# Count matrix of a graph network: GpSimd takes every fourth addition of two chains from VectorE

## The chip, the cores and the metric

The kernel runs on one core of one Trainium2 chip. The metric is device time in microseconds of one execution. Before the change the median of three runs is 2590.03 us (2588.35 to 2592.22).

## The reference

A graph has 3125 nodes with 96 features each and 50000 edges, sorted by destination `dst`. Four blocks follow each other, each with a residual and a layer norm. The part that this change touches prepares the first block, sixteen steps of propagation over the graph:

```python
loop = jnp.arange(N, dtype=edge_index.dtype)
row = jnp.concatenate([edge_index[0], loop])
col = jnp.concatenate([edge_index[1], loop])
norm = (deg_inv_sqrt[row] * deg_inv_sqrt[col])[:, None]
h = x
for _ in range(K):
    h_neighbors = jax.ops.segment_sum(norm * h[row], col, num_segments=N)
    h = (1.0 - ALPHA) * h_neighbors + ALPHA * x
```

`K` is 16, `ALPHA` is 0.1, and `deg` is the number of edges that end in a node, its own loop included. The second block gathers and sums over the same edges, the third does so with a weight for each edge, the fourth takes a maximum over them.

## The kernel before

The sums over edges are made as dense products. The kernel counts, for each pair of source and destination, how many edges join them, in a matrix `at` that stays in SBUF: 128 partitions (the source within a block of 128) by 25 blocks of sources by 3200 destinations, float16. Sixteen steps of the first block (`appnp`) and the second block then multiply by it on TensorE.

Four stages matter here, with a barrier of all engines between them. `prepare` computes degrees and tables. `build_counts` fills `at`. `appnp` adds the loops to `at` on GpSimd (L648, 25 tensor_tensors, one for each block of the diagonal), splits the scaled features into `parts` on VectorE and ScalarE (L710, L690, L715), and runs the products on TensorE (L616). Its product for a block of destinations waits for that block's loop (L804) and, in the first step, for the parts (L806); VectorE takes each product up (L740, L743) and makes the next parts (L750, L752).

`build_counts` works in slots. A slot is 128 edges that fall into one window of 8 destinations (`W`). For each slot TensorE multiplies two one-hot tables, `oneplace` (place of the source in its block) and `onekey` (block of the source and destination within the window), and gets 128 by 200 counts in PSUM (L606). VectorE makes the tables for eight slots at a time, a chunk: two tensor_tensor comparisons (L561) into a ring of three. ScalarE copies two slots at a time out of PSUM.

The first 392 slots (`NW`) have a window of their own, and ScalarE copies them straight into `at` (L534). Where a window holds more edges than one slot takes, up to 392 further slots (`MORE`) follow. ScalarE copies those into `counts`, a ring of eight pairs (L541), and VectorE adds each to the window that it belongs to: 25 runs of 8 columns of `at` (L585). Which window that is stands in a table in SBUF, `m.off`, and comes into a register by a load (L579) of eight entries at a time.

These additions go in two chains, `x` = 0 and 1 (`CHAINS`), one for the first half of the added slots and one for the second, so that two neighbouring additions never touch the same window. Within a chain each addition may fall on the same window as the one before it. So addition `j` of a chain waits until the semaphore `added[x]` stands at `j`, and counts it up by one. There are 196 steps `j` (`STEP`) with one addition of each chain. Every four steps (`LANES`) VectorE first makes the one-hots of the chunk that is two ahead of the one it adds (`LEAD`), then four steps of additions; four steps with their one-hots are called a round below. The chunk numbers end at 97, `CHUNKS` less one. The order on each engine is that in which the code is written.

GpSimd clears the spare columns of `at` at the head of `build_counts` (L516) and does nothing else in that stage.

Of the kernel before, what the change touches and what calls it, by code (L numbers as in the profile page):

```python
# [25 lines left out]
ALU = mybir.AluOpType  # L26
# [11 lines left out]
W = 8  # L38
NW = -(-N // (2 * W)) * 2
MORE = -(-T // 8) * 8  # L40
CHAINS = 2
STEP = MORE // CHAINS
# [5 lines left out]
LANES = 4  # L48
# [37 lines left out]
@contextmanager  # L86
def stage(nc, tag):

    used = []

    def sem(name):
        used.append(nc.alloc_semaphore(f"{name}_{tag}"))
        return used[-1]

    with ExitStack() as c:
        yield c, sem
    nc.clear_and_free_semaphores(used)
    nc.all_engine_barrier()
# [37 lines left out]
def bc_mid(ap, n):  # L136

    return ap.unsqueeze(1).to_broadcast([ap.shape[0], n, ap.shape[1]])
# [357 lines left out]
def build_counts(nc, m, d):  # L496


    with stage(nc, "build") as (c, sem):
        sb = lambda n, s, t: c.enter_context(nc.sbuf_tensor(n, s, t))  # L500
        CH, RING, LEAD, PAIRS = 2 * LANES, 3, 2, 8
        FIXED, CHUNKS = NW // CH, SLOTS // CH
        blank = sb("blank", [P, NP // 4], F32)
        emptied, mtz = sem("blank_made"), sem("weights_cleared")
        onekey = sb("onekey", [P, RING, 2, KEYS, LANES], F16)
        oneplace = sb("oneplace", [P, RING, 2, P, LANES], F16)
        counts = sb("counts", [P, PAIRS, 2, KEYS], F16)
        cleared = sem("spare_columns_cleared")
        onehot, product = sem("onehot_chunks"), sem("slot_products")
        copied, added = sem("pairs_copied"), [sem("first_chain_added"), sem("second_chain_added")]  # L510
        merged = sem("spare_columns_merged")
        b = c.enter_context(nc.Block())

        @b.gpsimd
        def _(g):
            nc.gpsimd.memset(m.at[:, :, NW * W:NP], 0.0).then_inc(cleared, 1)  # L516
            g.wait_ge(cleared, 1)

        @b.sync
        def _(sp):  # L520
            sp.wait_ge(emptied, 1)
            for k in range(MB):
                sp.dma_start(d.mt.rearrange("(k p a) -> p k a", p=P, a=NP)[:, k, :].rearrange("p (q a) -> p q a", q=4),
                             bc_mid(blank[:], 4)).then_inc(mtz, 16)
            sp.wait_ge(mtz, 16 * MB)

        @b.scalar
        def _(a):

            for n in range(SLOTS // 2):  # L530
                a.wait_ge(product, 2 * n + 2)
                pair = m.ps[:, n % 8, :].rearrange("p (a k) -> p a k", a=2)[:, :, 0:KEYS]
                if n < NW // 2:
                    nc.scalar.activation(m.at[:, :, 2 * W * n:2 * W * (n + 1)].rearrange("p i (a w) -> p i a w", w=W),  # L534
                                         pair.rearrange("p a (i w) -> p i a w", w=W), ACT.Copy).then_inc(copied, 1)
                else:
                    q = n - NW // 2
                    if q >= PAIRS:
                        a.wait_ge(added[0], q - PAIRS + 1)
                        a.wait_ge(added[1], q - PAIRS + 1)  # L540
                    nc.scalar.activation(counts[:, q % PAIRS, :, :], pair, ACT.Copy).then_inc(copied, 1)  # L541

        @b.vector
        def _(v):
            nc.vector.memset(blank[:], 0.0).then_inc(emptied, 1)

            def lanes_of(table, q):

                if q < FIXED:
                    return table[:, CH * q:CH * (q + 1)].rearrange("p (h j) -> p h j", h=2)  # L550
                at = LANES * (q - FIXED)
                return table[:, NW:SLOTS].rearrange("p (h j) -> p h j", h=CHAINS)[:, :, at:at + LANES]

            def onehots(q):
                if q >= RING:

                    v.wait_ge(product, CH * (q - RING + 1))
                for out, table, n in ((onekey, m.keyT, KEYS), (oneplace, m.lowT, P)):
                    lanes = lanes_of(table, q).unsqueeze(2).to_broadcast([P, 2, n, LANES])
                    iota = m.row4[:, 0:n, :].unsqueeze(1).to_broadcast([P, 2, n, LANES])  # L560
                    made = nc.vector.tensor_tensor(out[:, q % RING], lanes, iota, ALU.is_equal)  # L561
                made.then_inc(onehot, 1)

            for q in range(FIXED + LEAD):
                onehots(q)
            regs = [[v.alloc_register(f"window{x}_{j}") for j in range(CH)] for x in range(CHAINS)]

            def columns(reg):
                return m.at[:, :, bass.ds(v.snap(reg, min_val=0, max_val=NW * W), W)]

            v.wait_ge(cleared, 1)
            for j in range(STEP):
                if j % LANES == 0 and FIXED + LEAD + j // LANES < CHUNKS:
                    onehots(FIXED + LEAD + j // LANES)
                if j % CH == 0:
                    n = min(CH, STEP - j)
                    for x in range(CHAINS):
                        at = NW + x * STEP + j
                        v.load(regs[x][0:n], m.off[0:1, at:at + n])  # L579
                v.wait_ge(copied, NW // 2 + j + 1)  # L580
                for x in range(CHAINS):
                    window = columns(regs[x][j % CH])
                    if j >= 1:
                        v.wait_ge(added[x], j)
                    nc.vector.tensor_tensor(window, window,  # L585
                                            counts[:, j % PAIRS, x, :].rearrange("p (i w) -> p i w", w=W),
                                            ALU.add).then_inc(added[x], 1)
            v.load(regs[0][0:1], m.off[0:1, NW + STEP - 1:NW + STEP])
            window, spare = columns(regs[0][0]), m.at[:, :, NW * W:NW * W + W]
            for x in range(CHAINS):  # L590
                v.wait_ge(added[x], STEP)
            nc.vector.tensor_tensor(window, window, spare, ALU.add).then_inc(merged, 1)
            v.wait_ge(merged, 1)
            nc.vector.memset(spare, 0.0)

        @b.tensor
        def _(pe):
            for s in range(SLOTS):
                q, n = s // CH, s // 2

                h, j = (s % CH // LANES, s % LANES) if q < FIXED else (s % 2, s % CH // 2)
                if s % CH == 0:
                    pe.wait_ge(onehot, q + 1)
                if s >= 16 and s % 2 == 0:
                    pe.wait_ge(copied, n - 8 + 1)
                nc.tensor.matmul(m.ps[:, n % 8, 256 * (s % 2):256 * (s % 2) + KEYS], oneplace[:, q % RING, h, :, j],  # L606
                                 onekey[:, q % RING, h, :, j], start=True, stop=True).then_inc(product, 1)
# [1117 lines left out]
def program(nc, x, src_s, dst_s, w_s, src_rows, dst_rows, eaT, src_t, W0, b0, W1, b1, W2, b2,  # L1725
# [12 lines left out]
    with ExitStack() as c:  # L1738
# [18 lines left out]
        with ExitStack() as with_at:  # L1757
            m.at = with_at.enter_context(nc.sbuf_tensor("at", [P, NB, NP], F16))
            m.place = with_at.enter_context(nc.sbuf_tensor("place", [P, T], I32))
            m.w = with_at.enter_context(nc.sbuf_tensor("w", [P, T], F32))  # L1760
            with ExitStack() as k:
                m.keyT = k.enter_context(nc.sbuf_tensor("keyT", [P, SG * P], F16))
                m.lowT = k.enter_context(nc.sbuf_tensor("lowT", [P, SG * P], F16))
                m.off = k.enter_context(nc.sbuf_tensor("off_sb", [1, SG * P], I32))
                m.row4 = k.enter_context(nc.sbuf_tensor("row4", [P, KEYS, LANES], F16))

                prepare(nc, m, d)
                build_counts(nc, m, d)
            m.parts = with_at.enter_context(nc.sbuf_tensor("parts", [P, 2, NB, 2 * D], F16))
            appnp(nc, m, d)  # L1770
            m.y = with_at.enter_context(nc.sbuf_tensor("y_sb", [P, NB, D], F32))
            sage(nc, m, d)
# [57 lines left out]
```

## Time and profile before

| What | Before |
|---|---|
| Median of three runs | 2590.03 us (2588.35 to 2592.22) |
| The profiled execution | 2592.4 us, span 2590.6 us |
| Mean granted TensorE clock | 0.907 of full speed |
| TensorE busy over the span | 2102.7 us (81%) |
| VectorE busy | 1619.4 us (63%), 4651 instructions |
| ScalarE busy | 882.2 us (34%) |
| GpSimd busy | 1186.5 us (46%), 997 instructions |
| `build_counts`, added slots | 183.60 us (first addition) to 339.7 us |
| VectorE's 392 additions (L585) | 84.0 us busy, 261 ns each in the mean |
| VectorE's 98 pairs of one-hots (L561) | 96.5 and 67.1 us busy |

The shares of the page are means over the whole span, in which stages with different limits lie behind each other. Which engine sets the time of one stage is read from the busy times and the waits of that stretch. Two instructions of VectorE that follow each other overlap by some 0.06 us in the records, so the time from one start to the next is what counts, not the sum of durations.

### The profile page before, as it was taken

How to read it: one execution, taken by the hardware profiler on the slowest of the kernel's cores; microseconds unless marked ns; L12 is line 12 of the kernel's file. 1: busy time of each engine (PE TensorE's matmuls, PEld its weight loads, DVE VectorE, ACT ScalarE, POOL GpSimd, SP SyncE). 2: the span in 40 equal slices, each digit the busy share in tenths (PEclk: the TensorE clock that was granted, in tenths of full speed). 3: DMA queues.
4: the chain of work that ended last, by engine and by line, in shares of the span. 5: the costliest groups of instructions: out<-in, count | busy, mean ns of one | idle time of the engine just before them, and what ended most of it. 6: DMA issues, size and time to landing. Idle time of an engine off the chain costs nothing. (4 is left out here: it accounts for less than half of the span.)

```text
span 2590.6 us, 54718 instructions
## 1 busy us (share of the span) xinstructions
PE 2102.7 (81%) x21375; PEld 1841.3 (71%) x21375; DVE 1619.4 (63%) x4651; ACT 882.2 (34%) x1209; POOL 1186.5 (46%) x997
## 2 busy tenths in 40 slices
PE   4494469999999999997885996888887578888870
PEld 4232269999999999997882435777776567777760
DVE  7999975555555555575564006676666356676656
ACT  0395510000000000001210004788875068788720
POOL 0200057787877777730000001666665346666651
PEclk9995579999999999998987996999999679999975
DMA  3593012233333323320005842333443134434321
GB/s 128 173 408 119 1 23 21 21 30 30 21 22 28 30 21 27 24 27 7 2 1 220 349 162 62 113 113 118 128 132 95 41 79 128 134 112 125 121 85 27
DMA packets 150904, 227.14 MB, mean 88 GB/s; under 512 B 87649, under 2 KB 109825, under 8 KB 147106
## 3 DMA queue, kind: packets, MB, share of 16 engines
q1 hardware_dynamic: 70994, 186.72, 19.8%
q0 software_dynamic: 74688, 28.51, 12.0%
q10 hardware_dynamic: 5008, 9.07, 1.2%
q8 instruction: 134, 2.20, 0.3%
q14 instruction: 80, 0.66, 0.1%
HBM read 123.37 MB, written 100.84 MB: 87 GB/s over the span
## 5 line engine op out<-in xcount | busy, mean ns | idle before, releaser
L616 PE MATMUL ps<-parts,at 128*128 128x192 f16 x11250 | 948.2, 248 | 24.7 <-POOL at L648 14.8
L616 PEld LDWEIGHTS ps<-parts,at 128*128 128x128 f16 x11250 | 940.2, 99 | 27.2 <-issue 25.3
L1622 PE MATMUL ps<-yparts,source_onehots_c 128*128 128x192 f16 x7000 | 683.1, 249 | 121.1 <-issue 105.3
L1414 POOL DMA_INDIRECT messages_c<-y_table,srci_sb x504 | 501.5, 995 | 548.1 <-DMA y_table<-ytab 257.4
L1622 PEld LDWEIGHTS ps<-yparts,source_onehots_c 128*128 128x128 f16 x7000 | 575.8, 99 | 200.7 <-issue 182.0
L657 POOL DMA_INDIRECT weight_matrix<-w,place x392 | 608.6, 1553 | 163.8 <-issue 95.3
L1442 ACT ACTIVATE source_gaps_c<-sources_spread,unshift 128x1280 f16<-128x1280 f16 x216 | 294.6, 1364 | 19.3 <-issue 5.5
L740 DVE SCALAR_TENSOR_TENSOR t<-ps,coef,g 128x96 f32<-128x96 f32 x400 | 126.6, 316 | 248.4 <-PE ps L616 205.1
L1445 ACT ACTIVATE source_onehots_c<-source_gaps_c 128x1280 f16<-128x1280 f16 x216 | 274.4, 1270 | 6.9
L685 ACT ACTIVATE ea_limbs<-ea_in,ea_scale 128x392 f16<-128x392 f32 x32 | 19.9, 621 | 745.0 <-DMA ea_in<-in_eaT 740.1
L1497 DVE TENSOR_SCALAR source_onehots_c<-sources_spread,shift 128x1280 f16<-128x1280 f16 x484 | 262.2, 551 | 0.3
L1546 DVE SCALAR_TENSOR_TENSOR messages_c<-messages_c,brk 128x96 f32<-128x96 f32 x784 | 249.7, 318 | 18.2
L606 PE MATMUL ps<-onekey,oneplace 128*128 128x200 f16 x784 | 154.9, 358 | 80.4 <-DVE oneplace L561 80.4
L606 PEld LDWEIGHTS ps<-onekey,oneplace 128*128 128x128 f16 x784 | 79.0, 122 | 156.3 <-DVE oneplace L561 108.0
L1525 DVE TENSOR_TENSOR messages_c<-messages_c,ps 128x480 f32<-128x480 f32 x112 | 67.2, 600 | 166.0 <-remote 147.8
L1245 PE MATMUL ps<-weights,x_sb 128*96 128x512 f32 (+1 forms) x350 | 136.9, 554 | 24.6 <-DMA weights<-weight_matrix 24.6
L743 DVE SCALAR_TENSOR_TENSOR t<-ps,coef,t 128x96 f32<-128x96 f32 x400 | 127.2, 318 | 14.0
L750 DVE CAST parts<-t 128x96 f16<-128x96 f32 x375 | 97.1, 259 | 55.7 <-DVE t L743 1.0
L1245 PEld LDWEIGHTS ps<-weights,x_sb 128*96 128x96 f32 x350 | 55.1, 165 | 106.4 <-issue 81.6
L648 POOL TENSOR_TENSOR at<-at,ident 128x128 f16<-128x128 f16 x25 | 10.6, 470 | 244.8 <-issue 244.8
L1454 ACT ACTIVATE picked_pairs_c<-ps 128x384 f32<-128x384 f32 x140 | 60.3, 493 | 168.7 <-PE ps L1649 168.4
L541 ACT ACTIVATE counts<-ps 128x400 f16<-128x400 f32 x196 | 85.8, 629 | 69.0 <-PE ps L606 61.2
(359 smaller groups left out, 1525.8 us busy)
## 6 DMA issues: line engine op xcount, KB each, us to landing
weight_matrix<-blank SPq DMA_DIRECT2D x27, 1600.0 KB
weights<-weight_matrix SPq DMA_DIRECT2D x27, 1600.0 KB, 10.1
run_max<-messages_c SPq DMA_DIRECT2D x28, 960.0 KB
ea_c<-edge_limbs SPq DMA_DIRECT2D x28, 896.0 KB
edge_limbs<-ea_limbs SPq DMA_DIRECT2D x128, 98.0 KB
run_max<-messages_c SPq DMA_DIRECT2D x28, 384.0 KB
sources_spread<-sources_by_tile ACTq DMA_DIRECT2D x26, 320.0 KB
messages_c<-y_table,srci_sb POOLq DMA_INDIRECT x504
```

Of the source, the lines that this page charges most:

```text
L606: nc.tensor.matmul(m.ps[:, n % 8, 256 * (s % 2):256 * (s % 2) + KEYS], oneplace[:, q % RING, h, :, j], onekey[:, q % RING, h, :, j], start ...
L616: mm = nc.tensor.matmul(m.ps[:, bank, 0:2 * D], m.at[:, s, blk * P:(blk + 1) * P], parts[:, s, :], start=(s == 0), stop=(s == NB - 1))
L657: nc.gpsimd.indirect_dma_start(cells, bass.IndirectOffsetOnAxis(m.place[:, t:t + 1], 0), m.w[:, t:t + 1], None, compute_op=ALU.add).then_i ...
L740: nc.vector.scalar_tensor_tensor(t1[:, r % 2, :], m.ps[:, r % NBK, 0:D], coef[:, i:i + 1], g0[:, i, :], ALU.mult, ALU.add).then_inc(tmp1, 1)
L743: nc.vector.scalar_tensor_tensor(t2[:, r % 2, :], m.ps[:, r % NBK, D:2 * D], coef[:, i:i + 1], t1[:, r % 2, :], ALU.mult, ALU.add).then_in ...
L1245: mm = nc.tensor.matmul(m.ps[0:D, a // CW, 0:n], rows, mt[:, k % R, a:a + n], start=(k == 0), stop=(k == MB - 1))
L1414: nc.gpsimd.indirect_dma_start(msg[:, k % 2, j, :], None, d.yt, bass.IndirectOffsetOnAxis(m.srci[:, k * TURN + j:k * TURN + j + 1], 0)).th ...
L1442: nc.scalar.activation(gap[:], srcb[:, k % 2, :, :].rearrange("p i e -> p (i e)"), ACT.Abs, bias=m.unshift[:, b:b + 1]).then_inc(gapd, 1)
L1445: nc.scalar.activation(hot[:, b, :], gap[:], ACT.Relu, bias=1.0, scale=-1.0).then_inc(hota, 1)
L1497: nc.vector.tensor_scalar(hot[:, b, :], srcb[:, k % 2, :, :].rearrange("p i e -> p (i e)"), m.shift[:, b:b + 1], None, ALU.is_equal).then_ ...
L1546: nc.vector.scalar_tensor_tensor(msg[:, k % 2, j, :], prev, m.brk[:, TURN * k + j:TURN * k + j + 1], msg[:, k % 2, j, :], ALU.add, ALU.max ...
L1622: return nc.tensor.matmul(m.ps[:, i // 2, at:at + 2 * D], hot[:, b, i * P:(i + 1) * P], parts[:, b, :], start=(b == 0 and i % 2 == 0), sto ...
```

## The change

GpSimd makes both additions of every fourth step, `j` = 3, 7, 11 and so on, and VectorE skips these steps. The semaphores are the same: GpSimd's addition waits for `added[x]` to stand at `j` and counts it up, and VectorE's next addition of that chain waits for that. GpSimd loads its windows from `m.off` into registers of its own, two alternating ones for each chain, one entry at a time, and waits for `copied` as VectorE does. The new lines shift the line numbers: GpSimd's additions are L528 after the change, VectorE's L600, its one-hots L574, and L648 and L657 become L663 and L672.

```diff
--- before.py
+++ after.py
@@ -515,6 +515,19 @@
         def _(g):
             nc.gpsimd.memset(m.at[:, :, NW * W:NP], 0.0).then_inc(cleared, 1)
             g.wait_ge(cleared, 1)
+            g.wait_ge(emptied, 1)
+            at_of = [[g.alloc_register(f"pool_window{x}_{r}") for r in range(2)] for x in range(CHAINS)]
+            for j in range(LANES - 1, STEP, LANES):
+                r = j // LANES % 2
+                for x in range(CHAINS):
+                    g.load(at_of[x][r:r + 1], m.off[0:1, NW + x * STEP + j:NW + x * STEP + j + 1])
+                g.wait_ge(copied, NW // 2 + j + 1)
+                for x in range(CHAINS):
+                    window = m.at[:, :, bass.ds(g.snap(at_of[x][r], min_val=0, max_val=NW * W), W)]
+                    g.wait_ge(added[x], j)
+                    nc.gpsimd.tensor_tensor(window, window,
+                                            counts[:, j % PAIRS, x, :].rearrange("p (i w) -> p i w", w=W),
+                                            ALU.add).then_inc(added[x], 1)
 
         @b.sync
         def _(sp):
@@ -572,6 +585,8 @@
             for j in range(STEP):
                 if j % LANES == 0 and FIXED + LEAD + j // LANES < CHUNKS:
                     onehots(FIXED + LEAD + j // LANES)
+                if j % LANES == LANES - 1:
+                    continue
                 if j % CH == 0:
                     n = min(CH, STEP - j)
                     for x in range(CHAINS):
```

On VectorE the order loses 196 rows, 98 additions and the register instruction ahead of each. The places that the prediction speaks of lie on GpSimd.

GpSimd before, from the clearing of the spare columns in `build_counts` to the first DMA of `appnp` (ISA stands for instructions such as the clearing of semaphores at L97 or the loading of GpSimd's code for an operation at L648):

```order
L516 MEMSET at 128x25x64
L95 UNCONDITIONAL_BRANCH
L97 ISA
L644 UNCONDITIONAL_BRANCH
L648 ISA
L648 TENSOR_TENSOR at<-at,ident 128x128 x25
L657 DMA weight_matrix<-w,place 11059200x1 x392
```

The code for tensor_tensor is loaded in `appnp`, between the barrier and the first of the 25 additions.

GpSimd after the change, from the clearing on (TENSOR_LOAD is the load of a window into a register; of the two ISA ahead of the first addition one sets the address, and holds the wait for the chain's semaphore, and the other loads the code):

```order
L516 MEMSET at 128x25x64
L523 TENSOR_LOAD off_sb x2
L528 ISA x2
L528 TENSOR_TENSOR at<-at,counts 128x25x8
L528 ISA
L528 TENSOR_TENSOR at<-at,counts 128x25x8
L523 TENSOR_LOAD off_sb x2
L528 ISA
L528 TENSOR_TENSOR at<-at,counts 128x25x8
```

The loading of the code has moved to GpSimd's first addition, behind the wait for VectorE's; each later addition has one ISA, the address, ahead of it.

GpSimd after the change, at the end of the stage and the head of `appnp`:

```order
L523 TENSOR_LOAD off_sb x2
L528 ISA
L528 TENSOR_TENSOR at<-at,counts 128x25x8
L528 ISA
L528 TENSOR_TENSOR at<-at,counts 128x25x8
L95 UNCONDITIONAL_BRANCH
L97 ISA
L659 UNCONDITIONAL_BRANCH
L663 TENSOR_TENSOR at<-at,ident 128x128 x25
L672 DMA weight_matrix<-w,place 11059200x1 x392
```

There is no ISA between the branch and the 25 additions any more.

## Rows read from the trace of the kernel before

**Rows 1.** Stretches: window, its us, busy us (instructions) by engine, clock, DMA.

```profile
core 0: us, PE busy (x) PEld busy (x) DVE busy (x) ACT busy (x) POOL busy (x), PEclk, DMA share, GB/s
...
183.50:339.70 156.20, 76.08 (x377) 42.33 (x376) 149.81 (x484) 83.33 (x195) 0.00 (x0) 0.52 0.20 78
...
400.00:600.00 200.00, 200.00 (x2427) 200.00 (x2426) 115.55 (x396) 4.97 (x8) 155.86 (x101) 1.00 0.31 26
```

**Rows 2.** Waits of 183.5 to 339.7 us: engine, line, releaser: us, times, longest.

```profile
PE ps L606 <- DVE oneplace L561: 75.6, 46, 2.6
...
DVE at L585 <- issue: 5.7, 12, 1.0
DVE at L585 <- ACT counts L541: 1.8, 2, 1.4
```

**Rows 3.** Timeline, VectorE, one round: start us, us, engine, line, operation.

```profile
253.12 0.68 DVE L561 TENSOR_TENSOR oneplace<-lowT,row 128x1024 f16<-128x1024 f16 x1
253.72 1.70 DVE L585 TENSOR_TENSOR at<-at,counts 128x200 f16 x8
255.34 0.98 DVE L561 TENSOR_TENSOR onekey<-keyT,row 128x1600 f16<-128x1600 f16 x1
256.24 0.68 DVE L561 TENSOR_TENSOR oneplace<-lowT,row 128x1024 f16<-128x1024 f16 x1
```

**Rows 4.** Timeline, VectorE: first additions, and those of the last round.

```profile
183.60 1.80 DVE L585 TENSOR_TENSOR at<-at,counts 128x200 f16 x8 [1.43 <-ACT counts L541]
...
337.51 0.89 DVE L585 TENSOR_TENSOR at<-at,counts 128x200 f16 x4 [0.71 <-issue]
```

**Rows 5.** Timeline, head of the next stage: VectorE, GpSimd, TensorE.

```profile
347.14 0.66 DVE L715 TENSOR_TENSOR parts<-g,parts 128x480 f16<-128x480 f32 x1 [0.17 <-ACT parts L690]
347.71 0.18 DVE L717 TENSOR_TENSOR coef<-dinv 128x25 f32<-128x25 f32 x1
...
348.14 1.41 DVE L720 TENSOR_SCALAR g<-g 128x2400 f32<-128x2400 f32 x1
348.44 10.61 POOL L648 TENSOR_TENSOR at<-at,ident 128x128 f16<-128x128 f16 x25 [244.84 <-issue]
...
349.93 30.25 PE L616 MATMUL ps<-parts,at 128*128 128x192 f16 x330 [14.76 <-POOL at L648]
...
354.21 0.32 DVE L740 SCALAR_TENSOR_TENSOR t<-ps,coef,g 128x96 f32<-128x96 f32 x1 [1.27 <-PE ps L616]
...
355.03 4.09 DVE L750 CAST parts<-t 128x96 f16<-128x96 f32 x1
```

**Rows 6.** Instructions by line: ns min/median/max, first and last start us.

```profile
L648 POOL TENSOR_TENSOR at<-at,ident x25: 421/432/1388, 348.4 to 358.6; 128x128 f16<-128x128 f16 x25
L648 POOLq MODIFY_POOL_CONFIG  x2: 11/11/11, 341.3 to 341.3; - x2
...
L311 POOLq MODIFY_POOL_CONFIG  x2: 32/32/32, 86.8 to 86.8; - x2
L311 POOL PARTITION_ALL_REDUCE all_maxima<-emax x1: 371/371/371, 92.8 to 92.8; - x1
...
L750 DVE CAST parts<-t x375: 209/210/4091, 355.0 to 1127.2; 128x96 f16<-128x96 f32 x188
...
L516 POOL MEMSET at<- x1: 1431/1431/1431, 102.2 to 102.2; 128x1600 f16 x1
...
L579 DVEq TENSOR_LOAD <-off_sb x50: 342/597/1430, 180.6 to 336.9; - x50
```

**Rows 7.** Timeline of prepare: VectorE's last CAST and GpSimd behind it.

```profile
68.54 0.17 DVE L416 CAST at<-at 128x7 int32<-128x7 f32 x1
...
69.02 1.30 POOL L306 DMA_INDIRECT at<-in_dst_rows,at  x1 [59.69 <-DVE at L416]
```

**Rows 8.** Groups of 348.3 to 359.2 us: line, count, busy us, mean ns.

```profile
L728 DVE TENSOR_TENSOR back<-back,dinv 128x25 f32<-128x25 f32 x1 | 0.4, 356 | 0.0
```

## The prediction, made before the changed kernel ran

> **What bounds the kernel now.** The change lies in one stage, so I read the table of stretches first [rows 1]. In the stretch in which the added slots are put into the count matrix (183.5 to 339.7 us), VectorE is busy for 149.81 of 156.20 us, TensorE for 76.08, ScalarE for 83.33, GpSimd not at all. The waits of that stretch say the same from the other side [rows 2]: TensorE waits 75.6 us for VectorE's one-hots, while VectorE lacks only 5.7 us to issue and 1.8 us to ScalarE. VectorE is the bound here, and a microsecond taken off it is one off the kernel, if nothing takes its place.
>
> The timeline shows VectorE's rhythm [rows 3]. A round is onekey (0.98 us, the next instruction starts 0.90 after it), oneplace (0.68, next start after 0.60) and eight additions: the first starts at 253.72, the next onekey at 255.34, so 1.62 us for eight, a pitch of 0.203. This round, from oneplace to oneplace, is 3.12 us; rounds with register loads are longer. The first starts its additions at 183.60, the 49th at 337.51 [rows 4]: 48 rounds in 153.91 us, 3.21 each. I calculate against 3.21.
>
> **The change part by part.** VectorE drops 98 of its 392 additions, two a round: 0.41 us by the pitch. GpSimd makes them, behind VectorE's sixth addition of the round; VectorE goes on to the next one-hots and then waits for GpSimd on both chains, because each addition counts up the semaphore that the next one needs. What is queued behind that wait is all of VectorE, and TensorE and ScalarE behind it. So per round GpSimd has the time of the one-hots, 1.50 us from start to start, for two additions and two handovers.
>
> *GpSimd's addition.* The trace has none of 25 runs of 8. The nearest row is GpSimd's own f16 tensor_tensor of 128 contiguous elements, 25 in 10.61 us, one every 0.424 [rows 5]. Lower bound 0.42, if it is all overhead; upper bound 1.43, a memset of 25 runs of 64 [rows 6]. I take the first row by its elements, 0.424 x 200/128 = 0.66, as it is the same operation and type.
> [...]
>
> *The handover.* An instruction of VectorE that ends at 68.71 frees one of GpSimd at 69.02, 0.31 us [rows 7]. GpSimd's first addition of the next stage ends at 348.44 + 1.39 = 349.83 [rows 5, 6], and TensorE, which waited for it, starts at 349.93, 0.10 later [rows 5]. I take 0.31 and 0.10.
>
> *Can both run at the same time?* That decides the sign. In the stage behind this one GpSimd's 25 additions run beside VectorE [rows 5]. A CAST of VectorE with a median of 0.21 us [rows 6] starts at 355.03 and lasts 4.09, to 359.12; GpSimd's additions end at 359.05. The other way round, VectorE's tensor_scalar from 348.14 ends at 349.55; GpSimd's addition, started at 348.44, lasts 1.39 us instead of 0.42 and ends 0.28 after VectorE. So each can hold off the other until it is done. For the operation that counts here, a tensor_tensor with both inputs in SBUF, there is one short row: 25 elements in 0.356 us beside GpSimd [rows 8], against 0.18 for the same shape without it [rows 5]. VectorE was held up, once, by less than one of GpSimd's additions. I take it that the one-hots and GpSimd's additions run one after the other.
> By the Trainium skill (SBUF — State Buffer, Who interferes with whom), a VectorE instruction with two SBUF inputs contends with a GpSimd instruction that reads SBUF, and whichever starts first holds what they share for its whole length. That speaks against this change; by it a round is the serial one below, and without it the first rival's. The delayed tensor_tensor agrees with it as far as one short row can.
>
> *A round then.* GpSimd's request comes 0.31 us after the fifth addition, when onekey already runs. One-hots to their end 1.58 (0.90 + 0.68); GpSimd's first addition 0.44 behind that (0.28 x 200/128, its start being paid already); its second 0.66; handover 0.10; six additions 1.22. Sum 4.00, or 3.80 if VectorE's first addition slips in between GpSimd's two. I take 3.90, 0.69 more than now. Chunks end at number 97 and are made two ahead, so one-hots stand behind 46 of the 49 handovers: 46 x 0.69 = 32 us. Lower bound: 1.58 + 0.28 + 0.42 + 0.07 + 1.02 = 3.37, +0.16 a round, 7 us. Upper bound: 1.58 + 1.43 + 1.43 + 0.31 + 1.22 = 5.97, +2.76, 127 us.
>
> *The last three handovers* have no one-hots behind them: 0.31 + 2 x 0.66 + 0.10 = 1.73, less the 0.41 dropped, is +1.3 each, 4 us (2.5 by the low addition).
>
> *GpSimd's code load.* The order shows that the instruction which loads GpSimd's code for tensor_tensor moves from the head of the next stage to GpSimd's first addition, behind that one's wait. Now it is issued at 341.3, and the first addition starts at 348.44, 7.1 us later; the one before it, for the all-reduce, took 6.0 (86.8 to 92.8) [rows 5, 6]. So in the first round VectorE waits for it: 7.1 less the 1.5 that its one-hots cover, +5.6.
> In the next stage the load is gone. TensorE now starts there 14.8 us late, freed by GpSimd [rows 5], and later it is never idle (200.00 of 200 us [rows 1]), so an earlier start reaches the stage's end. What is late next is VectorE's parts, of which the last ends at 347.14 + 0.66 = 347.80 [rows 5]. The first product, from 349.93 to where VectorE takes it at 354.21, is 25 matmuls; five of them behind the last parts are 0.9, so it could end at 348.7: -5.5. But GpSimd's 10.6 us of additions would now fall on the making of those parts, ten tensor_tensors. Held up as the short one was, by 0.2 to 0.4 each, they give back 2 to 4 us; held until GpSimd's run ends, as the CAST was, they would come some 5 us later than the start of now. I take -3, with -5.5 and +5 as ends.
>
> *The rest.* GpSimd's register loads come while VectorE adds and makes one-hots, 2.7 us; VectorE's own have a median of 0.6 [rows 6]: nothing, and 0.5 a round late if they took the upper 1.43. ScalarE and TensorE have half the stretch free: nothing.
>
> **The sum:** 32 + 4 + 5.6 - 3 = +39. The profiled execution took 2592.4 us (span 2590.6), so 2631; the median of the runs shown is 2.4 lower, 2590.03, so I forecast **2629**.
>
> **The rivals.**
> *They do run side by side (faster).* If the one-hots don't hold GpSimd off, its pair ends 0.31 + 1.32 + 0.10 = 1.73 after VectorE's fifth addition, which is some 0.14 before onekey starts: at 1.59. The second chain is needed at 1.70. It just fits, and a round loses 0.41. Then -19 for 46 rounds, +4, +5.6, -5.5: -15, **2575**. It decides at a pair of 1.43 us. For it: the one tensor_tensor row is short and got its turn soon. Against: that row was delayed at all, and CAST and tensor_scalar show the hold in both directions.
> *GpSimd is slow on 25 short pieces (slower still).* With 1.0 us an addition a round is 1.58 + 2.0 + 0.10 + 1.22 = 4.90, +1.69; 46 of them are 78, with 6, 5.6 and -3: +87, **2677**. For it: the memset's 1.43. Against: that one writes eight times the elements.
> *GpSimd's addition is mostly start-up* that hides behind the one-hots: the low bound of the round, 7 + 2.5 + 5.6 - 3 = +12, **2602**. Against: 0.28 of 0.42 us came after VectorE was done.
>
> **How the numbers follow.** Forecast 0.66, side by side 0.14, short pieces 0.10, start-up 0.10. About 0.2% (5 us) is what a measurement can tell from no change. The range runs from the start-up case with the better end for the next stage, 2599, to the slow case at 0.95 us an addition, 2672; side by side and half of the slow case stay out, 0.19. Faster 0.14; within 0.2% 0.04, where side by side half holds; slower 0.82.
>
> **What would show it.** Right: a round of about 3.9 us; GpSimd's additions ending behind oneplace, and about 1 us of idle time a round ahead of VectorE's additions, put down to GpSimd; GpSimd's first addition of a pair with a long span, as it is held; a first round longer by 5 to 6 us; no code load in front of GpSimd's 25 additions. Wrong: GpSimd's pair ending inside the one-hots and rounds of 2.8 us (side by side); additions near 1 us with VectorE idle (short pieces). One-hots that are stretched themselves would mean that GpSimd got there first, with the same sum.

## The result, and the profile after

The changed kernel takes 2609.25 us (median, 2608.03 to 2615.32), the kernel before 2590.01 on the same occasions: a ratio of 1.0078 with a 95% interval of 1.0067 to 1.0089. The change costs 19.2 us. The forecast was 2629 in a range of 2599 to 2672. The profiled execution took 2612.9 us, span 2611.1.

The stretch of the added slots in the table of stretches, with the columns of [rows 1]; it runs here from VectorE's first addition to GpSimd's last:

```profile
core 0: us, PE busy (x) PEld busy (x) DVE busy (x) ACT busy (x) POOL busy (x), PEclk, DMA share, GB/s
182.90:360.90 178.00, 75.86 (x377) 42.27 (x376) 165.05 (x386) 85.58 (x195) 107.70 (x98) 0.51 0.17 68
```

It was 156 us long and is now 178. GpSimd is busy for 107.70 us where it did nothing. VectorE makes 98 additions less and is busy for 15 us more. It is still the bound: idle for 13 us of 178, by the waits of the same stretch (engine, line, releaser: us, times, longest):

```profile
DVE at L600 <- POOL at L528: 7.0, 2, 6.2
DVE at L600 <- issue: 3.2, 8, 0.6
DVE at L600 <- ACT counts L554: 2.7, 4, 1.4
```

Of the 7.0 us that VectorE waited for GpSimd, 6.2 are one wait. So the cost isn't a wait that a view of waits would show. It is in the length of VectorE's instructions. The timeline of one round (start us, us, engine, line, operation; L574 are the one-hots, L600 VectorE's additions, L528 GpSimd's):

```profile
251.70 0.98 DVE L574 TENSOR_TENSOR onekey<-keyT,row 128x1600 f16<-128x1600 f16 x1
251.75 2.32 POOL L528 TENSOR_TENSOR at<-at,counts 128x200 f16 x2 [1.21 <-DVE at L600]
252.60 1.05 DVE L574 TENSOR_TENSOR oneplace<-lowT,row 128x1024 f16<-128x1024 f16 x1
253.57 1.74 DVE L600 TENSOR_TENSOR at<-at,counts 128x200 f16 x6
...
255.23 0.98 DVE L574 TENSOR_TENSOR onekey<-keyT,row 128x1600 f16<-128x1600 f16 x1
```

GpSimd's pair starts 0.05 us after onekey and takes 2.32 us. Onekey keeps its 0.98. Oneplace takes 1.05 us against 0.68 [rows 3]. Six additions take 1.66 us, from 253.57 to 255.23, where eight took 1.62: at the old pitch they would take 1.22, so 0.44 are lost there. A round without register loads is 3.53 us instead of 3.12. What is gained is 0.41 (two additions), what is lost 0.37 + 0.44 = 0.81, net +0.40.

By line (ns least, median, most; first and last start):

```profile
L528 POOL TENSOR_TENSOR at<-at,counts x98: 548/1014/1360, 191.3 to 360.3; 128x200 f16 x98
L528 POOLq MODIFY_POOL_CONFIG  x2: 11/11/11, 184.3 to 184.3; - x2
...
L574 DVE TENSOR_TENSOR onekey<-keyT,row x98: 928/982/993, 102.4 to 351.7; 128x1600 f16<-128x1600 f16 x98
L574 DVE TENSOR_TENSOR oneplace<-lowT,row x98: 675/684/1054, 103.2 to 352.6; 128x1024 f16<-128x1024 f16 x98
```

An addition that nothing holds takes GpSimd 0.548 us, two together 1.07 (the first and the last pair, below). The median of all is 1.014, because most stand in wait behind a one-hot. The code load (MODIFY_POOL_CONFIG) is at 184.3, in the stage.

The first round and the last three in the timeline (L607 is VectorE's merge behind the last round):

```profile
182.90 1.38 DVE L600 TENSOR_TENSOR at<-at,counts 128x200 f16 x6 [1.44 <-ACT counts L554]
...
191.35 1.07 POOL L528 TENSOR_TENSOR at<-at,counts 128x200 f16 x2 [88.45 <-issue]
192.03 0.52 DVE L600 TENSOR_TENSOR at<-at,counts 128x200 f16 x1 [6.25 <-POOL at L528]
...
353.52 1.74 DVE L600 TENSOR_TENSOR at<-at,counts 128x200 f16 x6
...
358.26 1.56 DVE L600 TENSOR_TENSOR at<-at,counts 128x200 f16 x6 [0.71 <-POOL at L528]
359.80 1.07 POOL L528 TENSOR_TENSOR at<-at,counts 128x200 f16 x2 [1.21 <-DVE at L600]
361.08 0.26 DVE L607 TENSOR_TENSOR at<-at 128x200 f16 x1 [1.25 <-POOL at L528]
```

The additions of the first round start at 182.90, those of the 49th at 358.26: 48 rounds in 175.36 us, against 153.91 before [rows 4], 21.4 more. The first round takes 9.13 us (182.90 to 192.03), 5.9 above the mean round of before; in it VectorE waits 6.25 us for GpSimd's first addition, 7.05 after its code load was issued. The other 47 rounds bring 15.5 us, 0.33 each.

The last three rounds have no one-hots behind them, and GpSimd's last pair stands in the open: VectorE's merge waits 1.25 us for it. The same rounds before (L592 is the merge):

```profile
333.41 3.39 DVE L585 TENSOR_TENSOR at<-at,counts 128x200 f16 x16
...
339.97 0.26 DVE L592 TENSOR_TENSOR at<-at 128x200 f16 x1 [0.36 <-DVE at L585]
```

From their first addition to the merge they take 7.56 us (353.52 to 361.08) instead of 6.56, 1.0 more. The 46 rounds ahead of them take 170.62 us (182.90 to 353.52) instead of 149.81, 20.8 more. Without the first round, that is 14.9 for 45 rounds, 0.33 each. This is less than the 0.40 of a round without register loads. VectorE's waits for issue, which the rounds with register loads have, are 3.2 us in all instead of 5.7 [rows 2], and that accounts for a part of it.

The head of the next stage (L663 are GpSimd's 25 loops, L725 and L730 VectorE's parts, L631 the products):

```profile
362.34 14.95 POOL L663 TENSOR_TENSOR at<-at,ident 128x128 f16<-128x128 f16 x25 [1.47 <-POOLq L98]
...
366.78 0.88 DVE L725 TENSOR_TENSOR g<-x_sb,dinv_scaled 128x480 f32<-128x480 f32 x1
...
369.18 1.68 DVE L730 TENSOR_TENSOR parts<-g,parts 128x480 f16<-128x480 f32 x2
...
370.12 15.12 PE L631 MATMUL ps<-parts,at 128*128 128x192 f16 x161 [0.62 <-DVE parts L730]
```

GpSimd begins its loops with the stage, without a code load, and its 25 additions take 14.95 us instead of 10.61 [rows 5], while each of VectorE's parts takes 0.88 instead of 0.66. TensorE runs without a break from 370.12 on, when it is 15 matmuls into its first product. The stage after that one starts 17.8 us later than before (its first transpose at 1207.76 against 1189.98), where this one started 21.2 later (362.34 against 341.17 us): 3.4 us come back here.

### The profile page after: what moved, and what is told of

Read it like the earlier page. It is cut to its first block and busy times, and to the rows that moved or that the text cites. A ratio compares the mean times of both kernels' runs of the same rounds, so it can differ in the third digit from the quotient of the medians.

```text
span 2611.1 us, 54816 instructions
## 1 busy us (share of the span) xinstructions
PE 2103.5 (81%) x21375; PEld 1840.7 (70%) x21375; DVE 1634.5 (63%) x4553; ACT 884.4 (34%) x1209; POOL 1296.8 (50%) x1095
## 5 line engine op out<-in xcount | busy, mean ns | idle before, releaser
L631 PE MATMUL ps<-parts,at 128*128 128x192 f16 x11250 | 948.9, 248 | 21.9 <-DVE parts L730 11.9
L631 PEld LDWEIGHTS ps<-parts,at 128*128 128x128 f16 x11250 | 939.9, 99 | 25.3 <-issue 20.7
L672 POOL DMA_INDIRECT weight_matrix<-w,place x392 | 608.3, 1552 | 166.5 <-issue 93.8
L528 POOL TENSOR_TENSOR at<-at,counts 128x200 f16 x98 | 107.7, 1117 | 150.3 <-issue 88.4
```

The source lines that it names most:

```text
L631: mm = nc.tensor.matmul(m.ps[:, bank, 0:2 * D], m.at[:, s, blk * P:(blk + 1) * P], parts[:, s, :], start=(s == 0), stop=(s == NB - 1))
L672: nc.gpsimd.indirect_dma_start(cells, bass.IndirectOffsetOnAxis(m.place[:, t:t + 1], 0), m.w[:, t:t + 1], None, compute_op=ALU.add).then_i ...
```

## The experiments

All experiments are given against the kernel before, timed on the same chip.

**GpSimd's additions without their results.** VectorE keeps all additions; GpSimd adds zeros to spare columns of `at`, at the same places in the round.

```diff
+            zeros = blank[:, 0:100].bitcast(F16).rearrange("p (i w) -> p i w", w=8)
+            for j in range(LANES - 1, STEP, LANES):
+                g.wait_ge(copied, NW // 2 + j + 1)
+                for x in range(CHAINS):
+                    window = m.at[:, :, NW * W + W * (x + 1):NW * W + W * (x + 1) + 8]
+                    g.wait_ge(added[x], j + 1)
...
+                    nc.gpsimd.tensor_tensor(window, window, zeros, ALU.add).then_inc(spent[x], 1)
```

> VectorE keeps all 392 additions, and no engine waits for GpSimd. GpSimd adds zeros to spare columns of the count matrix (same shape, 128 x 25 x 8, two additions a round, 98 in all), each when VectorE has finished the round's additions. Theory of the ports (a GpSimd addition holds VectorE while it reads, about 0.37 us the first and 0.42 the second of a pair): oneplace 1.05 us instead of 0.68 and the first addition 0.6 instead of 0.26; 46 rounds of +0.79 are +36 us, less 3.4 because GpSimd's code for tensor_tensor is loaded before the next stage: +33 us, about 2623. Rival, the chain (VectorE loses time only because it waits for GpSimd's additions): nothing waits here, so -3 us, about 2587.

Measured 2621.17 us, ratio 1.0112 (1.0096 to 1.0127), +30. One round in the timeline (L598 are VectorE's additions here):

```profile
252.71 0.98 DVE L574 TENSOR_TENSOR onekey<-keyT,row 128x1600 f16<-128x1600 f16 x1
252.72 2.36 POOL L528 TENSOR_TENSOR at<-at,blank 128x200 f16<-128x200 f16 x2 [1.49 <-DVE at L598]
253.62 1.05 DVE L574 TENSOR_TENSOR oneplace<-lowT,row 128x1024 f16<-128x1024 f16 x1
254.59 2.07 DVE L598 TENSOR_TENSOR at<-at,counts 128x200 f16 x8
...
256.57 0.98 DVE L574 TENSOR_TENSOR onekey<-keyT,row 128x1600 f16<-128x1600 f16 x1
```

Oneplace is 1.05 us again, and the eight additions take 1.98 us to the next onekey instead of 1.62. No engine waits for GpSimd in this kernel, and VectorE loses all the same. The chain of semaphores is not what costs.

**The same places, written and not read.**

```diff
-                    nc.gpsimd.tensor_tensor(window, window, zeros, ALU.add).then_inc(spent[x], 1)
+                    nc.gpsimd.memset(window, 0.0).then_inc(spent[x], 1)
```

> As the run beside this one, but GpSimd clears the same spare columns instead of adding zeros: it writes 128 x 25 x 8 and reads nothing. Theory of the ports (it is GpSimd's reading that holds VectorE's second input): 0 us, about 2590, oneplace stays 0.68 us. Rival (any work of GpSimd in SBUF holds VectorE): oneplace above 0.9 us and +15 to +36 us.

Measured 2590.55 us, ratio 0.9998 (0.9989 to 1.0007). One round:

```profile
252.32 0.47 POOL L528 MEMSET at<- 128x200 f16 x2 [2.90 <-DVE at L598]
252.34 0.99 DVE L574 TENSOR_TENSOR onekey<-keyT,row 128x1600 f16<-128x1600 f16 x1
253.24 0.69 DVE L574 TENSOR_TENSOR oneplace<-lowT,row 128x1024 f16<-128x1024 f16 x1
```

GpSimd's two writes lie beside onekey, each 0.266 us long, and neither side is held. So it is GpSimd's reading that meets VectorE's two-input instructions. (A GpSimd instruction that reads one operand was not run.) By the Trainium skill (SBUF — State Buffer, Who interferes with whom), a VectorE instruction with two SBUF inputs contends with a GpSimd instruction that reads SBUF and not with one that only writes it. The two traces agree: a pair of additions begun beside onekey takes 2.36 us and lengthens oneplace to 1.05, a pair of clears there takes 0.47 us and leaves oneplace at 0.69. By the same page of the Trainium skill (SBUF — State Buffer, Terms), the ports that the two engines share are held for the full instruction; here oneplace is held for 0.37 us by an addition of 0.55, and the measurement decides.

**Half the elements.** The run beside the chain with windows of 25 x 4.

```diff
-                    window = m.at[:, :, NW * W + W * (x + 1):NW * W + W * (x + 1) + 8]
+                    window = m.at[:, :, NW * W + W * (x + 1):NW * W + W * (x + 1) + 4]
```

> As the run beside the chain (zeros to spare columns, nothing waits for GpSimd, 98 additions), with half the elements: 128 x 25 x 4. Theory: what holds VectorE is GpSimd's reading, so a hold is about half, 0.2 us: oneplace about 0.87 us, +0.4 a round, +18 us less 3.4, about 2605. Rival, a fixed hold for each GpSimd instruction: +30 us as with the whole window, 2621.

Measured 2604.34 us, ratio 1.0056 (1.0042 to 1.0070), +14 instead of +30. By line:

```profile
L574 DVE TENSOR_TENSOR oneplace<-lowT,row x98: 676/686/865, 104.0 to 347.0; 128x1024 f16<-128x1024 f16 x98
...
L528 POOL TENSOR_TENSOR at<-at,blank x98: 373/822/1206, 185.4 to 354.7; 128x100 f16<-128x100 f16 x98
```

Oneplace is at most 0.865 us: held for 0.18, half of 0.37. GpSimd's unheld addition is 0.373 against 0.557 in the run with whole windows. So 100 elements cost 0.18 us of GpSimd's time and of VectorE's, and the other 0.19 us of a GpSimd addition, which do not grow with the elements and are called its start below, cost VectorE nothing. (0.19 + 0.18 x 1.28 = 0.42 is the pitch of the loops of 128 elements [rows 5].)

**One chain alone.** GpSimd makes the second chain's addition of every fourth step, VectorE the first's.

```diff
-                for x in range(CHAINS):
+                for x in (1,):
...
-                if j % LANES == LANES - 1:
-                    continue
...
-                for x in range(CHAINS):
+                for x in range(1 if j % LANES == LANES - 1 else CHAINS):
```

> The change for the second chain alone: GpSimd makes one addition a round (49 in all), VectorE seven. Theory of the ports, priced by the addition: VectorE saves 0.2 us and is held about 0.4 once, +0.2 a round, 8 us for 46 rounds, with 6 for the code load in the first round, 1 for the last three rounds and -3.4 at the head of the next stage: +11 to +12 us, about 2602. Rival, priced by the handover (each round in which VectorE waits for GpSimd costs the same, however many additions are handed over): the 0.75 us a round of the change stays and only 0.2 is saved, +0.55 a round, so +28 us, about 2619.

Measured 2599.42 us, ratio 1.0036 (1.0024 to 1.0048), +9. One round:

```profile
252.81 0.99 DVE L574 TENSOR_TENSOR onekey<-keyT,row 128x1600 f16<-128x1600 f16 x1
252.84 1.37 POOL L528 TENSOR_TENSOR at<-at,counts 128x200 f16 x1 [1.91 <-DVE at L598]
253.71 1.05 DVE L574 TENSOR_TENSOR oneplace<-lowT,row 128x1024 f16<-128x1024 f16 x1
...
254.68 1.49 DVE L598 TENSOR_TENSOR at<-at,counts 128x200 f16 x7
...
256.10 0.98 DVE L574 TENSOR_TENSOR onekey<-keyT,row 128x1600 f16<-128x1600 f16 x1
```

A round is 3.29 us (252.81 to 256.10), 0.17 above 3.12: 0.37 for oneplace less 0.2 for the addition. VectorE's seven additions have their old pitch, 1.42 us. So the price goes by the addition and not by the handover, and each one that is moved loses.

**The code loaded early, with the change and without it.** GpSimd makes one addition of zeros at the head of the stage.

```diff
+            spare = m.at[:, :, NW * W + W:NW * W + 2 * W]
+            nc.gpsimd.tensor_tensor(spare, spare, blank[:, 0:100].bitcast(F16).rearrange("p (i w) -> p i w", w=W),
+                                    ALU.add).then_inc(cleared, 1)
+            g.wait_ge(cleared, 2)
```

> The change, with one GpSimd addition of zeros to spare columns at the head of the stage, so that the code for tensor_tensor is loaded while ScalarE copies the first slots. Theory: VectorE's wait of 6.25 us in the first round goes, 5.5 to 6 us less than the change, about 2603.5, 13 to 14 us over the kernel before. Rival (the first round's wait has another cause, such as the register loads): no less than the change, 2609.

Measured 2605.17 us, ratio 1.0052 (1.0038 to 1.0065), +14.2, against 1.0078 of the change. VectorE's first two rounds:

```profile
183.06 1.38 DVE L604 TENSOR_TENSOR at<-at,counts 128x200 f16 x6 [1.43 <-ACT counts L558]
...
186.23 0.62 DVE L604 TENSOR_TENSOR at<-at,counts 128x200 f16 x1
```

The additions of the second round start 3.17 us after those of the first instead of 9.13. The wait of the first round was the code load.

> The kernel before, with that one early addition of zeros alone; all other additions stay on VectorE. Theory: only the head of the next stage changes, where the code load of 7.1 us goes and GpSimd's 25 additions hold VectorE's parts: -3.4 us as between the two traces, about 2586.6. Rival (the gain at that place came from something else in the change): 0.

Measured 2587.73 us, ratio 0.9987 (0.9978 to 0.9996), -3.2. The head of the next stage, VectorE's parts (count, busy us, mean ns) and TensorE's products:

```profile
L720 DVE TENSOR_TENSOR parts<-g,parts 128x480 f16<-128x480 f32 x5 | 4.3, 870 | 0.0
...
349.29 12.91 PE L621 MATMUL ps<-parts,at 128*128 128x192 f16 x128 [0.62 <-DVE parts L720]
```

TensorE runs without a break from 349.29, 15 matmuls into its first product, where it began that product at 349.93 before [rows 5]. The parts are held here too, 0.870 us each.

**The early code, and the loops later.** GpSimd adds the loop of block 0 at once and the others when the parts are made.

```diff
             for i in range(NB):
+                if i == 1:
+                    g.wait_ge(ready, NB)
                 blk = m.at[:, i, i * P:(i + 1) * P]
```

> The kernel before with GpSimd's code loaded early, and at the head of the next stage GpSimd adds the loops of block 0 at once and those of the other 24 when VectorE has made its parts. Theory: parts are no longer held up (0.66 us each instead of 0.88), so TensorE's first product ends some 1.5 us earlier than with the early code alone: about -5 us against before, 2586. Rival (the later loops hold VectorE's CAST of the first rows up until TensorE has no free bank): no better than the early code alone, 2588, or worse.

Measured 2585.20 us, ratio 0.9981 (0.9972 to 0.9990), -5.1, the largest gain here over the kernel before. The same rows (L722 are the parts, L757 the CAST of the first rows):

```profile
L722 DVE TENSOR_TENSOR parts<-g,parts 128x480 f16<-128x480 f32 x5 | 3.3, 654 | 0.3 <-ACT parts L697 0.3
...
L757 DVE CAST parts<-t 128x96 f16<-128x96 f32 x4 | 1.3, 332 | 0.6
...
347.19 23.04 PE L621 MATMUL ps<-parts,at 128*128 128x192 f16 x264 [0.16 <-DVE parts L722]
```

The parts take 0.654 us, and TensorE runs without a break from 347.19, again 15 matmuls into the product. GpSimd's first addition of the stage starts at 341.17 here and at 341.51 with the early code alone, so that is 6.02 us into the stage instead of 7.78. The 1.8 us between the two runs rest on these traces, as the intervals of the two ratios overlap. The CAST that lasted 4.09 us before [rows 5] takes 0.33 on average; three of the four lie beside GpSimd's additions. That it is held until GpSimd has finished is thus no rule.

**GpSimd's first turn.** The early addition showed something that no theory had foreseen. Its row in the kernel before with the early code:

```profile
L520 POOL TENSOR_TENSOR at<-at,blank x1: 54504/54504/54504, 111.0 to 111.0; 128x200 f16<-128x200 f16 x1
```

It takes 54.5 us instead of 0.55, while VectorE makes one-hots without a pause. Three runs bear on the reason, by their traces. In the first GpSimd makes twelve such additions one after the other:

> The kernel before with twelve GpSimd additions of zeros, one after the other, at the head of the stage, while VectorE makes one-hots without a pause. In the run with one such addition it took 54.5 us, and ended about when VectorE had its first short pause. Theory (VectorE's instructions follow each other so closely that GpSimd gets no turn until VectorE has to wait): the first again about 54 us, each of the next 1 to 2 us, as VectorE then waits in every chunk. Rival (the 54 us belong to the code that is loaded): the others about 0.55 us each, or one VectorE instruction more, with VectorE in either rhythm.

GpSimd's twelve, and VectorE's one-hots about the end of the first (L567):

```profile
L521 POOL TENSOR_TENSOR at<-at,blank x12: 888/1188/54569, 110.6 to 176.5; 128x200 f16<-128x200 f16 x12
...
164.09 0.68 DVE L567 TENSOR_TENSOR oneplace<-lowT,row 128x1024 f16<-128x1024 f16 x1
164.69 1.35 DVE L567 TENSOR_TENSOR onekey<-keyT,row 128x1600 f16<-128x1600 f16 x1
165.97 1.05 DVE L567 TENSOR_TENSOR oneplace<-lowT,row 128x1024 f16<-128x1024 f16 x1
166.93 1.35 DVE L567 TENSOR_TENSOR onekey<-keyT,row 128x1600 f16<-128x1600 f16 x1
```

The first takes 54.6 us, the others 1.2 at the median. From 164.69 on each of VectorE's instructions is 0.37 us longer: now the two take turns at each instruction, though VectorE has no pause there. The theory had expected VectorE to wait, and it does not. The 54 us do not belong to GpSimd's addition as such. That they belong to its code isn't settled by this run: its rival allowed each later addition one instruction of VectorE more, as seen.

In the second the DMAs that clear the weight matrix start only after ScalarE's 180th copy (`sp.wait_ge(copied, 180)` ahead of them).

> As the kernel before with the early code, but the 27 DMAs that clear the weight matrix wait until ScalarE has copied 180 pairs (some 178 us), so that no DMA traffic lies beside GpSimd's early addition. Theory (VectorE's unbroken one-hots keep GpSimd from its first turn): the early addition again takes some 54 us and ends near 165. Rival (its code, or what else it needs, comes late because the DMA engines are full): it ends within 1 to 3 us of its start at 111.

```profile
110.71 53.94 POOL L520 TENSOR_TENSOR at<-at,blank 128x200 f16<-128x200 f16 x1 [7.63 <-issue]
```

53.9 us, with the DMA engines idle. It isn't their load.

In the third VectorE waits once for TensorE, ahead of chunk 20:

```diff
-                    v.wait_ge(product, CH * (q - RING + 1))
+                    v.wait_ge(product, CH * (q if q == 20 else q - RING + 1))
```

> As the kernel before with the early code, but VectorE waits once, ahead of chunk 20 of its one-hots, until TensorE has multiplied all chunks before it (a pause of 1 to 3 us at about 133 us). Theory (GpSimd gets its first turn at VectorE's first pause): the early addition ends at about 134 to 136 us, 23 to 25 us after its start. Rival (it ends at a fixed time, for another reason): 54 us, near 165.

GpSimd's addition, and VectorE's one-hots about the pause:

```profile
110.08 23.01 POOL L520 TENSOR_TENSOR at<-at,blank 128x200 f16<-128x200 f16 x1 [6.96 <-issue]
...
131.99 0.68 DVE L566 TENSOR_TENSOR oneplace<-lowT,row 128x1024 f16<-128x1024 f16 x1
134.38 0.99 DVE L566 TENSOR_TENSOR onekey<-keyT,row 128x1600 f16<-128x1600 f16 x1 [1.71 <-PE ps L611]
```

It ends at 133.09, 0.4 us after oneplace ended at 132.67 and VectorE paused. So neither its code nor a fixed moment held it. A GpSimd instruction whose request meets a running stream of VectorE's two-input instructions can be kept out for long, and a pause of VectorE lets it in: this is shown, by one run. What let it in near 165 in the other runs is not: in the run of twelve oneplace from 164.09 and onekey from 164.69 follow each other at the usual 0.60 us, and no pause can be seen. The early addition took 53.9 to 54.6 us in all five runs that have it without the pause, so a limit in time from the request is a rival that no run here tests. Why GpSimd then takes turns without a pause, in the run of twelve and in each round of the change, is open as well.

## Why the prediction was right, and where its sum was not

The direction came out as forecast, and so did the core of the mechanism: VectorE's and GpSimd's reading take turns, and a moved addition costs VectorE more than it saves. The size did not: of the 39 us forecast, 19 came. The place did not either: VectorE hardly waits for GpSimd. Nearly all of the difference lies in the round and the last three handovers, 32 + 4 us forecast and 14.9 + 1.0 measured. By the prediction's own steps:

- *Can both run at the same time?* No, as forecast from one short row; the run beside the chain and the clears show it for these instructions (+30 us by reading, 0 by writing). But the step let each engine hold the other until it is done, from the CAST and the tensor_scalar. The short row had pointed to less, 0.18 us beside additions of 0.42, and the prediction read it so and did not use it.
- *A round then.* This term was mis-sized: +0.69 a round was taken, +0.33 measured. The step put GpSimd's whole pair behind the end of the one-hots, 0.44 + 0.66 + 0.10. But GpSimd gets its turn between onekey and oneplace, so the end of its first addition and the start of its second lie beside oneplace, and its second reads beside VectorE's first addition. What VectorE pays is only the time in which GpSimd reads, 0.37 and 0.44 of a round. The low bound of the round, 3.37, was nearer (3.53) than the value taken, 3.90. The step also set 3.90, a round without register loads, against 3.21, the mean of all; against its like, 3.12, it is 0.78, and the measured 3.53 is 0.41.
- *The last three handovers.* +4 us forecast, +1.0 measured.
- *GpSimd's addition.* 0.66 was taken, by the elements, and 0.55 measured. The half window shows a start of 0.19 us that doesn't grow with them.
- *The code load.* +5.6 forecast, +5.9 measured, and shown by the early load.
- *The next stage.* -3 forecast out of -5.5 for the earlier start and 2 to 4 for held parts; -3.4 between the traces, -3.2 with the early code alone, -5.1 with the parts unheld.
- *What would show it.* Idle time of VectorE put down to GpSimd, about 1 us a round, did not appear. The hold is inside VectorE's instructions, and only their length shows it. The prediction gave one-hots that are stretched the same sum; oneplace was stretched, and the sum was about half.

Between the two traces, 21.2 us more up to the end of the stage and 3.4 back in the next make 17.8. The profiled executions differ by 20.5 us and the medians by 19.2; the rest lies in later stages, whose code is the same, and within what single executions differ by (2608.03 to 2615.32).

Of the rivals, side by side fell with the run beside the chain, and short pieces with an addition of 0.55 us instead of 1.0. Start-up, at 2602, came nearer to the measured 2609 than the forecast of 2629: GpSimd's start hides, as it said, but two thirds of the addition are reading, and that does not hide.

## What to carry to other kernels

VectorE and GpSimd are not two engines for work that reads two operands from SBUF: here GpSimd's addition took 0.37 to 0.44 us of VectorE's time to save 0.2. Where VectorE was the bound with such instructions, GpSimd could clear beside it at no cost, but not add. The small gain in this kernel was elsewhere: load GpSimd's code while it has nothing to do, and keep its reading away from VectorE's critical instructions.

## What the runs showed of the hardware that was not expected

- A GpSimd addition of 0.55 us that was first requested while VectorE ran two-input instructions back to back took 54 us (53.9 to 54.6 in five runs); with a pause of VectorE made at 132.7 us it took 23.0 and ended in it. Once it had its turn, the next ones alternated with VectorE's instructions, about 1.2 us each.
- A hold shows as duration and not as waiting: oneplace 1.05 us instead of 0.68, a first addition of 0.62 instead of 0.26.
- GpSimd's memset of 25 x 8 elements takes 0.266 us and holds nobody.
